# A graph layer and a Mamba layer on one core: skip term and softplus correction moved off VectorE

**Profile.** How to read it: one execution, slowest core, us unless ns; L and a number is a source line. 1 busy time by engine, 2 the same in 40 slices (tenths; PEclk the granted TensorE clock), 3 DMA queues, 4 the chain that set the end, 5 groups by cost and what they waited for, 6 DMA issues and landing times.

```text
span 4823.5 us, 79085 instructions
## 1 busy us (share of the span) xinstructions
PE 4265.3 (88%) x22912; PEld 3583.8 (74%) x22912; DVE 4420.1 (92%) x5009; ACT 3170.8 (66%) x7216; POOL 3011.3 (62%) x2794
## 2 busy tenths in 40 slices
PE   7989999898989989988989989898989989898864
PEld 6877777777777777777777777777777777777754
DVE  5059999999999999999999999999999999999998
ACT  2057766666776666677666667766676766767773
POOL 0046666666666666666666666666666666667665
PEclk9999999999999999999999999999999999999977
DMA  6444433333434334333333343433433433334300
GB/s 229 162 148 127 131 123 119 119 123 128 127 120 132 114 119 132 120 126 125 127 118 123 123 126 125 128 117 117 126 129 124 132 121 114 126 124 127 99 1 5
DMA packets 311047, 585.42 MB, mean 121 GB/s; under 512 B 34736, under 2 KB 34992, under 8 KB 309968
## 3 DMA queue, kind: packets, MB, share of 16 engines
q1 hardware_dynamic: 310480, 578.99, 37.1%
HBM read 562.08 MB, written 16.78 MB: 120 GB/s over the span
## 4 chain that ended last, share of the span: by engine, by line
PE 40%; DVE 25%; issue 18%; ACT 13%; POOL 1%; DMA 1%; DVEq 1%; ACTq 0%; SPq 0%; POOLq 0%
DVE hx L850 15%; PE g L1054 14%; PE y L1070 9%; PE m L1128 5%; ACT hx L597 5%; PE m L1089 4%; DVE m L910 3%; ACT bc L723 2%; DVE state L862 2%; PE m L1136 2%; PE m L1165 1%; PE m L1150 1%; ACT u L654 1%; DVE u L910 1%; DVE y L867 1%
## 5 line engine op out<-in xcount | busy, mean ns | idle before, releaser
L452 POOL TENSOR_TENSOR bx<-du,bc 128x1024 f32<-128x1024 f32 x1024 | 2420.6, 2364 | 1347.3 <-DVE hx L850 1120.5
L597 ACT ACTIVATE hx<-delta,a_neg 128x256 f32<-128x256 f32 x4096 | 1747.8, 466 | 1080.8 <-DVE state L862 1052.6
L850 DVE TENSOR_TENSOR_SCAN hx<-hx,bx 128x1024 f32<-128x1024 f32 x1024 | 2344.1, 2289 | 51.8 <-issue 26.8
L1054 PE MATMUL g<-adj_sb,sup_sb 128*128 128x256 f32 x8192 | 2044.2, 395 | 1.2 <-DVE x1n L840 1.0
L1054 PEld LDWEIGHTS g<-adj_sb,sup_sb 128*128 128x128 f32 x8192 | 1561.4, 201 | 195.4 <-DMA sup_sb<-support 2.4
L860 DVE TENSOR_TENSOR pr<-hx,bc 128x1024 f32<-128x1024 f32 x1024 | 1253.3, 1224 | 50.9 <-DVE hx L850 18.8
L1070 PE MATMUL y<-ident,pr 128*128 128x128 f32 x8192 | 1122.4, 282 | 42.2 <-DVE y L875 41.4
L1070 PEld LDWEIGHTS y<-ident,pr 128*128 128x128 f32 x8192 | 994.6, 146 | 163.5 <-issue 78.4
L1128 PE MATMUL m<-xc,wc 128*128 128x256 f32 x2048 | 500.0, 387 | 104.4 <-DVE u L910 92.5
L1128 PEld LDWEIGHTS m<-xc,wc 128*128 128x128 f32 x2048 | 376.2, 191 | 196.0 <-DVE u L910 129.4
L1165 PE MATMUL m<-xs,pick 96*128 96x256 bf16 x1024 | 187.3, 299 | 113.9 <-ACT bc L723 71.4
(11 more groups left out here) (94 smaller groups left out, 3096.5 us busy)
## 6 DMA issues: line engine op xcount, KB each, us to landing
adj_sb<-adj_g SPq DMA_DIRECT2D x1024, 256.0 KB, 2.7
sup_sb<-support SPq DMA_DIRECT2D x1024, 256.0 KB, 3.1
delta<-x_tok SPq DMA_DIRECT2D x16, 512.0 KB, 3.9
support<-y SPq DMA_DIRECT2D x16, 512.0 KB, 2.9
xin<-x_fm SPq DMA_DIRECT2D x32, 256.0 KB, 2.7
out<-ob SPq DMA_DIRECT2D x32, 256.0 KB, 2.0
bc<-w_in_t SPq DMA_DIRECT2D x2, 2048.0 KB, 11.8
bx<-w_out SPq DMA_DIRECT2D x2, 1024.0 KB, 10.1
```

What stands on the lines that cost most here:

```text
L452: pool.tensor_tensor(bx[:, j % BX_RING, :].rearrange("p (a t) -> p a t", t=T), v, bc[:, 0, ITEM * q:ITEM * q + ITEM, :].rearrange("p n (a ...
L597: ins = act.activation(h_bank[i % EX_RING][:, a * T:(a + 1) * T], delta[:, d, :], ACT.Exp, scale=a_neg[:, n:n + 1])
L850: dve.tensor_tensor_scan(hs, hs, bx[:, r, o:o + SG * 2 * T], 0.0, ALU.mult, ALU.add).then_inc(scan_done, 1)
L1054: ins = pe.matmul(g_bank[:, f * T:(f + 1) * T], sup_sb[:, r % RING, kt % KL * F + f * P:kt % KL * F + (f + 1) * P], adj_sb[:, r % RING, kt ...
```

**Old kernel.**

| | us |
|---|---|
| median of 3 runs | 4822.18 |
| range of the runs | 4822.15 to 4822.63 |
| time of the profiled execution | 4825.73 |
| its span in the trace | 4823.5 |
| PE (TensorE) busy | 4265.3 (88%) |
| DVE (VectorE) busy | 4420.1 (92%) |
| ACT (ScalarE) busy | 3170.8 (66%) |
| POOL (GpSimd) busy | 3011.3 (62%) |
| mean granted TensorE clock | 0.941 |

**Reference program.**

```python
def _mamba(x, W_in, conv_w, conv_b, W_xproj, W_dt, b_dt, A_log, Dp, W_out):
    xz = jnp.einsum('bld,ed->ble', x, W_in)
    u, z = jnp.split(xz, 2, axis=-1)
    ...
    u = sum((u_pad[:, k:k + u.shape[1], :] * conv_w[:, k] for k in range(D_CONV))) + conv_b
    u = jax.nn.silu(u)
    dbc = jnp.einsum('bld,ed->ble', u, W_xproj)
    dt, B_ssm, C_ssm = jnp.split(dbc, [DT_RANK, DT_RANK + D_STATE], axis=-1)
    delta = jax.nn.softplus(jnp.einsum('blr,dr->bld', dt, W_dt) + b_dt)
    ...
        dA = jnp.exp(d_t[..., None] * A)
        h = dA * h + (d_t * u_t)[..., None] * B_t[:, None, :]
        y_t = jnp.einsum('bds,bs->bd', h, C_t)
    ...
    y = y.transpose(1, 0, 2) + u * Dp
    y = y * jax.nn.silu(z)
    return jnp.einsum('bld,ed->ble', y, W_out)
...
x = x + (adj @ (layernorm(x) @ gnn_weight) + gnn_bias)
x = x + fc2(_mamba(fc1(layernorm(x))))
```

**Change tried.** The skip term u D is no longer added by VectorE: ScalarE scales a tile of u into a buffer, and TensorE adds it to the same PSUM sum with two more transposes per tile. In softplus, ScalarE writes max(x, 0) and |x| straight from PSUM and computes (1 + e) - 1 in two passes; the two remaining subtractions are made by GpSimd instead of VectorE, as two 512-column operations. The bank that holds x is released after ScalarE has read it. The work estimates that place the adjacency matmuls are adapted. Semaphore counts are renumbered; only part of that is shown.

```diff
+SPA, SPP = 8, 5
...
+AT_SKIP = 2
...
-    w = 0.44 * len(sums_at(i)) + 0.25 * (i % PAIRS == AT_BACK)
+    w = 0.44 * len(sums_at(i)) + 0.22 * any(n % PAIRS == 0 for n in sums_at(i)) + 0.25 * (i % PAIRS == AT_BACK)
...
-    w += 0.8 * (i % PAIRS == AT_GATE) + 0.6 * (i == AT_STORE) + 0.8 * (i == AT_GREAD)
+    w += 0.4 * (i % PAIRS == AT_GATE) + 0.6 * (i == AT_STORE) + 0.8 * (i == AT_GREAD)
     w += 0.6 * (i in (AT_MEAN + 1, AT_XN))
     w += 1.26 * (AT_TAPS <= i < AT_SILU and (i - AT_TAPS) % UZ_STEP < 2)
-    w += 1.2 * (i - 3 in range(AT_DT, AT_DT + 3 * (E // 2 - 1), 3) or i - 3 - LAST_SLACK == AT_DT_LAST)
...
+        spw = sb("spw", [P, 2 * T])
...
+        skip = sb("skip", [P, 2, T])
...
                 if j % (2 * D_ITEMS) == 0:
-                    pool.wait_ge(sp_pool, count(s, h, 3 * E // 2, 3 * (d // 2) + 2))
+                    pool.wait_ge(sp_pool, count(s, h, SPP * E // 2, SPP * (d // 2) + 4))
...
             def softplus(s, h, g, step):
 
                 dl = delta[:, 2 * g:2 * g + 2, :].rearrange("p a t -> p (a t)")
-                at = count(s, h, 3 * E // 2, 3 * g)
+                at = count(s, h, SPP * E // 2, SPP * g)
+                if step == 3:
+
+                    pool.wait_ge(sp_act, count(s, h, SPA * E // 2, SPA * g + 8))
+                    pool.tensor_tensor(spw[:, :], spw[:, :], spa[:, :], ALU.subtract).then_inc(sp_pool, 1)
+                    pool.wait_ge(sp_pool, at + 1)
+                    pool.tensor_tensor(spl[:, :], spl[:, :], spw[:, :], ALU.subtract).then_inc(sp_pool, 1)
                 if step == 4:
-                    pool.wait_ge(sp_dve, count(s, h, E, 2 * g + 2))
-                    pool.wait_ge(sp_act, count(s, h, 3 * E, 6 * g + 6))
+                    pool.wait_ge(sp_pool, at + 2)
                     pool.tensor_tensor(dl, dl, spl[:, :], ALU.add).then_inc(sp_pool, 1)
                 if step == 5:
-                    pool.wait_ge(sp_pool, at + 1)
+                    pool.wait_ge(sp_pool, at + 3)
                     pool.tensor_tensor(du[:, 2 * g:2 * g + 2, :].rearrange("p a t -> p (a t)"), dl,
                                        u[:, h, 2 * g:2 * g + 2, :].rearrange("p a t -> p (a t)"),
                                        ALU.mult).then_inc(sp_pool, 1)
                 if step == 6:
-                    pool.wait_ge(sp_pool, at + 2)
+                    pool.wait_ge(sp_pool, at + 4)
                     pool.wait_ge(first_done, count(s, h, E, 2 * g + 2))
                     pool.tensor_tensor(delta[:, 2 * g:2 * g + 2, 0], big[:, :], one[:, :].to_broadcast([P, 2]),
                                        ALU.mult).then_inc(sp_pool, 1)
...
                 if step == 1:
 
 
-                    c = count(s, h, 3 * E, 6 * g)
+                    c, q = count(s, h, SPA * E // 2, SPA * g), count(s, h, SPP * E // 2, SPP * (g - 1))
+                    again = not (isinstance(s, int) and s == 0 and h == 0 and g == 0)
                     act.wait_ge(p_mm, count(s, h, GROUPS, dt_group(g) + 1))
+                    if again:
+                        act.wait_ge(sp_pool, q + 1)
                     for a in range(2):
-                        e = 2 * g + a
-                        act.activation(delta[:, e, :], m_bank[dt_group(g) % 2][:, a * T:(a + 1) * T], ACT.Identity,
-                                       bias=cols[:, C_BDT + e:C_BDT + e + 1]).then_inc(sp_act, 1)
-                    act.wait_ge(sp_act, c + 2)
-                    again = not (isinstance(s, int) and s == 0 and h == 0 and g == 0)
+                        b = cols[:, C_BDT + 2 * g + a:C_BDT + 2 * g + a + 1]
+                        x = m_bank[dt_group(g) % 2][:, a * T:(a + 1) * T]
+                        act.activation(delta[:, 2 * g + a, :], x, ACT.Relu, bias=b).then_inc(sp_act, 1)
+                        act.activation(spa[:, a * T:(a + 1) * T], x, ACT.Abs, bias=b).then_inc(sp_act, 1)
+                    act.wait_ge(sp_act, c + 4)
+                    act.activation(spa[:, :], spa[:, :], ACT.Exp, scale=-1.0).then_inc(sp_act, 1)
+                    act.wait_ge(sp_act, c + 5)
                     if again:
-                        act.wait_ge(sp_dve, count(s, h, E, 2 * g))
-                    x2 = delta[:, 2 * g:2 * g + 2, :].rearrange("p a t -> p (a t)")
-                    act.activation(spa[:, :], x2, ACT.Abs).then_inc(sp_act, 1)
-                    act.wait_ge(sp_act, c + 3)
-                    act.activation(spa[:, :], spa[:, :], ACT.Exp, scale=-1.0).then_inc(sp_act, 1)
-                    act.wait_ge(sp_act, c + 4)
-                    act.activation(m_bank[dt_group(g) % 2][:, :], spa[:, :], ACT.Identity, bias=1.0).then_inc(sp_act, 1)
+                        act.wait_ge(sp_pool, q + 2)
+                    act.activation(spw[:, :], spa[:, :], ACT.Identity, bias=1.0).then_inc(sp_act, 1)
+                    act.wait_ge(sp_act, c + 6)
+                    act.activation(spw[:, :], spw[:, :], ACT.Identity, bias=minus_one[:, :]).then_inc(sp_act, 1)
                     if again:
-                        act.wait_ge(sp_pool, count(s, h, 3 * E // 2, 3 * g - 2))
+                        act.wait_ge(sp_pool, q + 3)
                     act.activation(spl[:, :], spa[:, :], ACT.Ln, bias=1.0).then_inc(sp_act, 1)
...
-                act.wait_ge(sp_pool, count(s, h, 3 * E // 2, 3 * g + 1))
+                act.wait_ge(sp_pool, count(s, h, SPP * E // 2, SPP * g + 3))
...
+            def scale_skip(s, h, d):
+
+                if d > 1 or not (isinstance(s, int) and s == 0 and h == 0):
+                    act.wait_ge(sum_done, count(s, h, SLOTS, (d - 2) * PAIRS + 1))
+                act.activation(skip[:, d % 2, :], u[:, h, d, :], ACT.Identity,
+                               scale=cols[:, C_D + d:C_D + d + 1]).then_inc(skip_done, 1)
...
+                    if i % PAIRS == AT_SKIP:
+                        scale_skip(s, h, i // PAIRS)
...
-            def add_skip(s, h, d):
-
-                dve.wait_ge(y_back, count(s, h, E, d + 1))
-                dve.scalar_tensor_tensor(y_bank[:, T:2 * T], u[:, h, d, :], cols[:, C_D + d:C_D + d + 1], y_bank[:, T:2 * T],
-                                         ALU.mult, ALU.add).then_inc(y_skip, 1)
-
             def gate(s, h, d):
 
                 if d == 0 and not (isinstance(s, int) and s == 0 and h == 0):
                     dve.wait_ge(o_mm, count(s, h, 1, 0))
-                dve.wait_ge(y_skip, count(s, h, E, d + 1))
+                dve.wait_ge(y_back, count(s, h, E, d + 1))
                 dve.tensor_tensor(y2[:, d, :], y_bank[:, T:2 * T], z[:, h, d, :], ALU.mult).then_inc(y_done, 1)
...
-            def correct(s, h, g):
-
-                dve.wait_ge(sp_act, count(s, h, 3 * E, 6 * g + 5))
-                spw = m_bank[dt_group(g) % 2]
-                dve.scalar_tensor_tensor(spw[:, :], spw[:, :], -1.0, spa[:, :], ALU.add,
-                                         ALU.subtract).then_inc(sp_dve, 1)
-
-            def rectify(s, h, g):
-
-                dve.wait_ge(sp_dve, count(s, h, E, 2 * g + 1))
-                x2 = delta[:, 2 * g:2 * g + 2, :].rearrange("p a t -> p (a t)")
-                dve.scalar_tensor_tensor(x2, x2, 0.0, m_bank[dt_group(g) % 2][:, :], ALU.max, ALU.subtract).then_inc(sp_dve, 1)
...
-                for g in range(E // 2):
-                    if g == E // 2 - 1 and i == AT_DT_LAST + 3 + LAST_SLACK:
-                        (correct, rectify)[step](s, h, g)
-                    elif g < E // 2 - 1 and i == AT_DT + 3 * g + 3 and following:
-                        (correct, rectify)[step](s + h, 1 - h, g)
-                if i % PAIRS == AT_GATE:
+                if i % PAIRS == AT_GATE and step:
                     if i > PAIRS:
-                        (add_skip, gate)[step](s, h, i // PAIRS - 1)
+                        gate(s, h, i // PAIRS - 1)
                     elif before:
-                        (add_skip, gate)[step](s - 1 + h, 1 - h, E - 1)
+                        gate(s - 1 + h, 1 - h, E - 1)
 
...
                 if np_ == 0 and not (first and d == 0):
                     pe.wait_ge(y_done, count(s, h, E, d))
+                if np_ == 0:
+                    pe.wait_ge(skip_done, count(s, h, E, d + 1))
+                    for b in range(TB):
+                        pe.matmul(y_bank[:, b * P:(b + 1) * P], skip[:, d % 2, b * P:(b + 1) * P], ident[:, :], start=(b == 0), stop=False,
+                                  is_transpose=True, skip_group_check=True)
                 for a in range(2):
                     for b in range(TB):
                         ins = pe.matmul(y_bank[:, b * P:(b + 1) * P], pr[:, i % PR_RING, a * T + b * P:a * T + (b + 1) * P], ident[:, :],
-                                        start=(np_ == 0 and a == 0 and b == 0), stop=(np_ == PAIRS - 1 and a == 1),
+                                        start=False, stop=(np_ == PAIRS - 1 and a == 1),
                                         is_transpose=True, skip_group_check=True)
```

(22 more changed lines are left out.)

**Forecast.** The prediction took VectorE to bound the main loop: 299 us removed, less about 110 us of ScalarE and GpSimd waits around softplus and about 20 us for TensorE, leaves 170 us gained. It forecast 4650 us, range 4560 to 4760.

**After the run.** Slower: a run takes 2.5% more time than it did.

The changed kernel takes 4945.17 us (median of 4 runs, 4944.08 to 4946.61) against 4822.41 us before: a ratio of 1.0254, 95% interval 1.0236 to 1.0272. It is slower by 123 us. The profiled execution has a span of 4944.8 us, against 4823.5.

What follows compares the result with a forecast made beforehand.

Steps and rivals of the forecast that it cites:

- VectorE bounds the loop: Main loop: VectorE is busy 19.3 to 19.8 us in each of three 20 us windows, so it sets the time.
- the ceiling: Most the change could gain: some 300 us of VectorE busy time removed, 9.4 us for each of 32 chunks.
- The skip's gain is mostly kept: Main loop: of the skip's 3.9 us per chunk taken off VectorE, most stays as gain, with some of the removed waits.
- TensorE takes a part: Main loop: 512 added transposes, 70 us in all, make TensorE the bound of a shortened chunk; about 20 us net lost.
- About 110 us are given back around softplus: Softplus stretch: most of the 5.5 us per chunk of correction time removed turns into ScalarE and GpSimd waits.
- The ring of four products: GpSimd around softplus: its ring of products can lend about 11 us against 10.2 us per chunk of added passes.
- The strongest way to a slower time: Softplus stretch: ScalarE-GpSimd handoffs put 13.2 us per chunk on the path against 9.4 saved, giving 4944 us; slower had chance 0.09.
- GpSimd's passes were priced rightly: Softplus groups: two more GpSimd passes per group at 1.27 us each, 326 us in all, 10.2 us per chunk.

**Why the prediction was wrong.**

The forecast was 4650 us with a range of 4560 to 4760; the change made the kernel slower, 4945 us. The main cause: softplus of a group is now a chain between ScalarE and GpSimd, both of which run their lists in order, and GpSimd's two new subtractions (1.27 us each) make ScalarE stand 3.3 us per chunk at a wait for delta, ahead of exps that the next scan needs and that depend on none of it. With only the third group's wait put one slot later the kernel took 4851.7 us, 26 us more than the kernel before instead of 123, though every pass was kept.

- **VectorE bounds the loop, and up to 9.4 us per chunk could be had.** Nothing measured goes past the ceiling, and the busy time fell by 269 us. But as a price for the correction's part it was wrong where it counts. With VectorE's correction cut to 8 columns and nothing moved elsewhere, the kernel before gained 93 us for 134 us of busy time, and in the softplus stretch 0.9 of 3.1 us per chunk: for two of the three groups the exps are made just in time, behind 3.2 us of ScalarE's work per group, and the correction passes filled that wait. A busy share of 19.3 to 19.8 us in 20 doesn't tell such time from time on the path.
- **The skip's gain is mostly kept, and TensorE takes a part.** Right in direction, and better than said: with the skip part alone the kernel took 4695 us, 130 us less, for passes that had kept VectorE busy for 124 us. The 20 us put down for TensorE's 512 transposes were not there to be seen; the one new wait was for ScalarE, 0.5 us per chunk.
- **About 110 us are given back around softplus.** This is the step that failed. It was taken as a share of what the correction saved (5.5 us per chunk, 176 us), as if waits could at worst eat the saving. With the softplus part alone the kernel took 5044 us, 219 us more: the part gave back its saving and 219 us beyond it. In place of 110 us the term should have been about 176 + 219 = 395 us, and what makes it so long is the chain described above: ScalarE stands for GpSimd with the next scan's exps behind it in its list.
- **The ring of four products can lend about 11 us.** Products were not what was missing: after the change scans wait 443 us for exps, and no wait for a product is near that. But ScalarE waits for GpSimd's softplus passes themselves (108 us for delta, 41 us for the buffer), and these come after products in GpSimd's list, with no ring between. With the two subtractions cut to 8 columns, all waits kept, the kernel took 4827 us, the time of before. With ScalarE's second extra pass cut to 8 columns instead it took 4938 us: for the most part it only arrived at its waits sooner.
- **The strongest way to a slower time, 4944 us.** It named the place, each group passing from ScalarE to GpSimd and back, and its time is that measured. Its arithmetic isn't what happened, though: it put all 13.2 us of added busy time on the path against 9.4 saved. Measured, the six scans of the stretch lost 7.1 us per chunk, of which GpSimd's subtractions account for 4.6 (33.02 less 28.42 us), and the rest of the chunk gained 3.5. That 4944 is so close to the measured 4945 us is luck. Slower deserved far more than the chance of 0.09 that it got.

GpSimd's passes were priced rightly, at 1.27 us. The page "GPSIMD Engine Reference" of the Trainium skill, section "Performance versus the Vector engine", gives an add of 2048 float32 columns 4497 ns on GpSimd against 2293 ns on VectorE, 1.96 times as long. The trace agrees roughly: 512 columns took 1272 ns on GpSimd and 688 ns on VectorE, 1.85 times as long, though in VectorE's case as one fused pass with an operand in PSUM.

Left open: the 26 us by which the kernel with the moved wait is still slower than before, in spite of the skip's 130. The intervals at slots 48, 52 and 54 are longer by 3.6 us per chunk (18.95 against 15.34), some 115 us in all, which takes most of the skip's gain. They end in scans that wait for exps behind ScalarE's longer burst (4.1 against 3.2 us) and a wait of 1.2 us for the buffer that GpSimd reads; a second buffer wasn't tried. Nor is it shown why both parts together lose 34 us more than the sum of each; the trace only says where a part of it stands, a new wait of 0.7 us per chunk for exps at slot 4.

**What to carry to other kernels.**

Price a move of work by the list it is put into and what stands behind it there: on an engine that runs in order, a wait for a slower partner holds up everything behind, related or not. Where a stage is a handshake between two engines, count the round trip against the time to the next thing that the bottleneck needs, not busy shares, and put the wait as late in the list as its own user allows. And before relieving a busy engine, ask at each place whether its next input would be ready any sooner; work that fills such a gap is free.

**What the runs showed of the hardware.**

- TensorE's clock: after a pause of 8.5 us the granted clock stood at 0.50 (1.2 GHz) from 2478 to 2486 us, so through the first 4 us of new work, in which 15 matmuls ran against 25 in the next 4 us at 0.93. The page "TensorE: Matmul & The Clock Gate" of the Trainium skill, section "What's actually happening", says that the throttled state is the default and activity releases it; these rows agree. Over the whole span the clock was 0.941 before, 0.933 after and 0.946 with the moved wait.
- ScalarE's two new passes are alike, 512 columns from and to the same memory, but for how the bias is given:

```profile
L708 ACT ACTIVATE spw<-spw,minus_one 128x512 f32<-128x512 f32 x128 | 92.4, 722 | 4.2
L706 ACT ACTIVATE spw<-spa 128x512 f32<-128x512 f32 x128 | 80.7, 631 | 12.8
```

The pass whose bias is read from a column (L708) took 91 ns more than the one whose bias is a constant in the instruction (L706).
